# A recommender tower with three product layers, from 32 half blocks of 1024 columns to 64 chunks of 512 columns

### Which function is being tuned?

```python
e = jnp.stack([tbl_f[ids[:, f]] for f in range(39)], axis=1)      # [2048, 39, 16]
x0 = xk = e
for idx, (W, b) in enumerate([(w0, b0), (w1, b1), (w2, b2)]):     # W: (39, 39 or 64, 128)
    z = jnp.einsum('bhd,bkd,hks->bsd', x0, xk, W) + b[None, :, None]
    z = jax.nn.relu(z)
    if idx != 2:
        xk = z[:, :64, :]
        direct.append(z[:, 64:, :])
    else:
        direct.append(z)
z = jnp.sum(jnp.concatenate(direct, axis=1), axis=-1)             # [2048, 256]
h = jnp.concatenate([z, dense_ctx], axis=1)
h = jnp.maximum(h @ W_top1 + b_top1, 0.0)
h = jnp.maximum(h @ W_top2 + b_top2, 0.0)
y = h @ W_top3
```

### What was edited?

The kernel is rewritten around chunks of 32 samples with all 16 dimensions (512 columns, one bank), 64 of them. Phases go (0,c), (2,c-1), (1,c); the loop holds eight chunks, and a section before and one behind it the other eight. Tiles go in groups of two (1024 columns); a group is whole, shared (high part by ScalarE, low part by GpSimd) or own (product in PSUM, high part by ScalarE, low part by VectorE). Layer 0 has 3 whole and 4 split tiles, layers 1 and 2 have 10 and 10. Layer 0's first operand is copied to PSUM by ScalarE. x0_rep becomes a ring of 32 tiles of 512 columns, so that its transfers have rows of 2 KB. Gathers are dealt out over all of GpSimd's low parts, ids are loaded by the SyncE queue, the reduction over the 16 dimensions is one instruction per chunk, and the dense layers run once per 256 samples.

```diff
-BLOCKS = BATCH // ROWS
-HALF = DIM // 2 * ROWS
+COLS = 512
+SAMPLES = COLS // DIM
+CHUNKS = BATCH // SAMPLES
+STEPS = 8
+LOOPS = CHUNKS // STEPS - 1
-SPLIT = {0: (1, 3), 1: (1, 2, 4, 6, 7, 9, 10, 11, 13, 14, 15, 18),
-         2: (1, 2, 4, 7, 9, 10, 12, 13, 15, 17, 18, 19)}
-VECTOR_LOWS = {(0, A): (), (0, B): (1,), (1, A): (1, 2, 7, 11, 13, 15), (1, B): (7, 13, 14),
-               (2, A): (4, 7, 13, 18), (2, B): (2, 7, 13, 18)}
-P_RING, HI_RING = 6, 4
+GROUPS = {
+    0: [((LAST_0, SHORT_0), OWN), ((0, 1), SHARED), ((2, 3), WHOLE), ((4,), WHOLE)],
+    1: [((0, 1), SHARED), ((2, 3), WHOLE), ((4, 5), SHARED), ((6, 7), WHOLE), ((8, 9), SHARED),
+        ((10, 11), WHOLE), ((12, 13), SHARED), ((18, 19), OWN), ((14, 15), WHOLE), ((16, 17), WHOLE)],
+}
+GROUPS[2] = GROUPS[1]
+ORDER = {
+    0: [(0, "high"), (1, "high"), (0, "low"), (2, "whole"), (1, "low"), (3, "whole")],
+    1: [(0, "high"), (1, "whole"), (0, "low"), (2, "high"), (3, "whole"), (2, "low"),
+        (4, "high"), (5, "whole"), (4, "low"), (6, "high"), (7, "high"), (6, "low"),
+        (8, "whole"), (7, "low"), (9, "whole")],
+}
+P_RING, HI_RING = 8, 4
+def steps_of(chunks):
+    return [x for c in chunks for x in ((0, c), (2, c - 1), (1, c))]
...
-        acc = ctx.enter_context(nc.psum_tensor("acc", [128, 2, HALF], f32))
-        x1 = ctx.enter_context(nc.psum_tensor("x1", [128, HALF], f32))
-        x2 = ctx.enter_context(nc.psum_tensor("x2", [128, HALF], f32))
+        acc = ctx.enter_context(nc.psum_tensor("acc", [128, 2, COLS], f32))
+        x1 = ctx.enter_context(nc.psum_tensor("x1", [128, COLS], f32))
+        x2 = ctx.enter_context(nc.psum_tensor("x2", [128, COLS], f32))
+        own_prod = ctx.enter_context(nc.psum_tensor("own_prod", [128, 2, COLS], f32))
+        spare = ctx.enter_context(nc.psum_tensor("spare", [128, 2, COLS], f32))
+        own, own_last = x1, spare[:, 0, :]
...
+            with pool.Fori(0, LOOPS) as j:
+                lows = [g for g in LOOP.groups if g.kind == SHARED]
+                for r in range(2):
+                    part = lows[len(lows) // 2 * r:len(lows) // 2 * (r + 1)]
+                    for k, g in enumerate(part):
+                        low_part(LOOP, g, Counts(LOOP, j))
+                        if k == 0:
+                            pool.wait_ge(ids_loaded[r], 16 * (j + 2))
+                            pool.wait_ge(turned_ready, TURNS * (2 * j + 1 + r))
+                        for f in range(FIELDS * k // len(part), FIELDS * (k + 1) // len(part)):
+                            gather(f, r)
...
+            def low_part(section, g, before):                          # VectorE, own groups
+                dve.wait_ge(hi_ready, before.splits + g.s + 1)
+                nc.vector.tensor_tensor(prod_lo[:, p, :], own_prod[:, 0, :], prod_hi[:, hi, :].bitcast(f32),
+                                        ALU.subtract)
+                nc.vector.tensor_tensor(prod_hi[at, hi + 1, :], own_prod[at, 1, :],
+                                        prod_hi[at, hi + 1, :].bitcast(f32),
...
+                        x = (x1, x2)[p.layer - 1][:]                   # own or own_last in layer 0
+                        to = own_prod[:] if g.kind == OWN else prod[:, slot:slot + n, :]
+                        nc.vector.tensor_tensor(to, x.unsqueeze(1).to_broadcast([128, n, COLS]), operand,
+                                                ALU.mult).then_inc(prod_ready, 1)
+                        if g.i in LOW_AFTER[p.layer]:
+                            low_part(section, p.groups[LOW_AFTER[p.layer][g.i]], before)
...
+                        elif part == "high":
+                            pe.wait_ge(hi_ready, before.splits + g.s + 1)
+                            for i, t in enumerate(g.tiles):
+                                if g.kind == OWN and i == 1:
+                                    if p.layer > 0:
+                                        last = nc.tensor.matmul(z, w_lo[0:KEPT, k, :], prod_hi[0:KEPT, hi + 1, :], ...)
+                                    continue
+                                nc.tensor.matmul(z, w_hi[:, k, :], prod_hi[:, hi + i, :], ...)
+                                last = nc.tensor.matmul(z, w_lo[:, k, :], prod_hi[:, hi + i, :], ...)
```

More of the change, by code:

```diff
@@ L65 @@
-RELOADED = {SHORT_0: 0, LAST_0: 1, OWN_LAST: 2}
-PAIR_SLOTS = 5
-P_RING, HI_RING = 6, 4
[L68 to L96, removed]
@@ L99 @@
-class Section:
[L107 to L162, removed]
@@ L165 @@
[L165 to L168, removed]
+COLS = 512
+SAMPLES = COLS // DIM
+CHUNKS = BATCH // SAMPLES
+PER_BLOCK = ROWS // SAMPLES
+STEPS = 8
+LOOPS = CHUNKS // STEPS - 1
+TOP_ROWS = STEPS * SAMPLES
+CONTEXT, TOP1, TOP2 = 16, 512, 256
+WHOLE, SHARED, OWN = "whole", "shared", "own"
@@ new lines, with __init__, done_at @@
+ORDER[2] = ORDER[1]
+LOW_AFTER = {0: {1: 0}, 1: {8: 7}, 2: {8: 7}}
+REDUCE_AT = 7
+P_RING, HI_RING = 8, 4
+SPLIT = {layer: sorted(t for tiles, kind in GROUPS[layer] if kind != WHOLE for t in tiles) for layer in GROUPS}
+WHOLES = {layer: sorted(t for tiles, kind in GROUPS[layer] if kind == WHOLE for t in tiles) for layer in GROUPS}
+WHOLE_LIST = [(layer, t) for layer in GROUPS for t in WHOLES[layer]]
+SPLIT_LIST = [(layer, t) for layer in GROUPS for t in SPLIT[layer]]
+class Group:
+    def __init__(self, phase, i, n, s, shared, own):
+        self.phase, self.i, self.n = phase, i, n
+        self.tiles, self.kind = GROUPS[phase.layer][i]
+        self.s, self.shared, self.own = s, shared, own
+        self.at = {}
+    @property
+    def done_at(self):
+        return max(self.at.values())
@@ new lines, with __init__, find @@
+class Phase:
+    def __init__(self, layer, chunk, n):
+        self.layer, self.chunk, self.n = layer, chunk, n
+        self.groups, self.order = [], []
+class Section:
+    def __init__(self, phases):
+        self.phases = []
+        self.groups = []
+        s = shared = own = at = 0
+        for n, (layer, chunk) in enumerate(phases):
+            p = Phase(layer, chunk, n)
+            for i in range(len(GROUPS[layer])):
+                g = Group(p, i, len(self.groups), s, shared, own)
+                p.groups.append(g)
+                self.groups.append(g)
+                s += g.kind != WHOLE
+                shared += g.kind == SHARED
+                own += g.kind == OWN
+            for i, part in ORDER[layer]:
+                p.groups[i].at[part] = at
+                p.order.append((p.groups[i], part, at))
+                at += 1
+            self.phases.append(p)
+        self.splits, self.shared, self.own, self.steps = s, shared, own, at
+        self.split_groups = [g for g in self.groups if g.kind != WHOLE]
+    def find(self, layer, chunk):
+        return next(p for p in self.phases if (p.layer, p.chunk) == (layer, chunk))
@@ L171 @@
+def steps_of(chunks):
+    return [x for c in chunks for x in ((0, c), (2, c - 1), (1, c))]
+FIRST = Section([(0, 0), (1, 0)] + steps_of([1]))
+LOOP = Section(steps_of(range(2, 2 + STEPS)))
+LAST = Section(steps_of(range(2, STEPS)) + [(2, STEPS - 1)])
+assert len(LOOP.groups) % P_RING == 0 and LOOP.splits % HI_RING == 0
 class Counts:
@@ L176, in so_far, with p_slot, hi_slot, p_free @@
             return 0 if section is FIRST else j * of(LOOP) + of(FIRST)
-        self.units = so_far(lambda x: len(x.units))
         self.groups = so_far(lambda x: len(x.groups))
         self.splits = so_far(lambda x: x.splits)
-        self.pool_lows = so_far(lambda x: x.pool_lows)
-        self.vector_lows = so_far(lambda x: x.splits - x.pool_lows)
+        self.shared = so_far(lambda x: x.shared)
+        self.own = so_far(lambda x: x.own)
+        self.steps = so_far(lambda x: x.steps)
         self.phases = so_far(lambda x: len(x.phases))
[L183 to L190, removed]
+        self.chunk = 0 if section is FIRST else STEPS * j
+def p_slot(section, g):
+    return (g.n + (0 if section is FIRST else len(FIRST.groups))) % P_RING
+def hi_slot(section, g):
+    return (g.s + (0 if section is FIRST else FIRST.splits)) % HI_RING
+def p_free(section, g):
+    if g.n >= P_RING:
+        return section.groups[g.n - P_RING].done_at
+    return None if section is FIRST else LOOP.groups[g.n - P_RING].done_at - LOOP.steps
+def hi_free(section, g):
+    if g.s >= HI_RING:
+        return section.split_groups[g.s - HI_RING].done_at
+    return None if section is FIRST else LOOP.split_groups[g.s - HI_RING].done_at - LOOP.steps
+def x_slot(chunk, t):
+    return (TILES * chunk + t) % RING_X
 def build(nc, ids, tables, w0, w0_mirror, w12_whole, w12_split, bias0, bias1, bias2,
@@ L318, in load_pair_slot, with load_ids @@
-            def load_pair_slot(j, half, item, before):
+            for r in range(2):
+                sp.dma_start(ids_sb[:, r, :], ids[r * ROWS:(r + 1) * ROWS, :]).then_inc(ids_loaded[r], 16)
+            for dst, src in ((raw_direct, w0), (raw_mirror, w0_mirror),
+                             (raw[:, n_split_0:, :], w12_split), (w_whole[:, n_whole_0:, :], w12_whole)):
```

(166 more changed lines are left out.)

670 lines of the change are left out of this document (243 added, 427 removed).

### Where does the old version spend its time?

How to read it: one execution, slowest core, us unless ns; L and a number is a source line. 1 busy time by engine, 2 the same in 40 slices (tenths; PEclk the granted TensorE clock), 3 DMA queues, 4 the chain that set the end, 5 groups by cost and what they waited for, 6 DMA issues and landing times.

```text
span 2793.7 us, 31123 instructions
## 1 busy us (share of the span) xinstructions
PE 2510.5 (90%) x8256; PEld 1497.3 (54%) x8256; DVE 2586.6 (93%) x2043; ACT 1192.8 (43%) x1233; POOL 1927.4 (69%) x1092
## 2 busy tenths in 40 slices
PE   0689999999899999999999999999989999999997
PEld 0355556555455555556556555555555555555654
DVE  1589999999999999999999999999999999999995
ACT  0244444444444444444444444444444444444442
POOL 5678587775868768587776868768587775855442
PEclk9899999999999999999999999999999999999998
DMA  2987777878678886778877778887777888777870
GB/s 88 232 198 176 174 181 184 204 174 176 169 161 206 191 166 170 172 179 203 205 166 180 174 164 203 195 181 174 173 180 179 206 180 175 173 164 190 197 161 0
DMA packets 158179, 490.58 MB, mean 176 GB/s; under 512 B 29568, under 2 KB 40192, under 8 KB 157904
## 3 DMA queue, kind: packets, MB, share of 16 engines
q1 hardware_dynamic: 135376, 484.87, 71.9%
q0 software_dynamic: 20480, 5.47, 3.1%
q10 hardware_dynamic: 2304, 0.01, 0.0%
HBM read 480.02 MB, written 10.23 MB: 175 GB/s over the span
## 4 chain that ended last, share of the span: by engine, by line
POOL 38%; issue 32%; DVE 13%; PE 10%; DMA 4%; ACT 1%; DVEq 0%; POOLq 0%; SPq 0%; ACTq 0%
POOL prod_lo L419 20%; POOL emb L411 17%; DVE prod L552 10%; PE acc L756 9%; DMA emb<-tbl,ids_sb 3%; DVE prod_lo L490 1%; DVE part_sums L499 1%; DMA pair_shift<-x_dram 1%; DVE prod_hi L490 1%; DMA x_rep<-x_dram 0%; ACT prod_hi L648 0%; POOL ids_sb L408 0%; PE acc L711 0%; PE acc L703 0%; PE acc L701 0%
## 5 line engine op out<-in xcount | busy, mean ns | idle before, releaser
L419 POOL TENSOR_TENSOR prod_lo<-prod,prod_hi 128x1024 fp32r<-128x1024 f32 x448 | 1120.2, 2504 | 628.0 <-ACT prod_hi L648 623.4
L552 DVE TENSOR_TENSOR prod<-x,x_rep 128x1024 f32<-128x1024 f32 (+1 forms) x1280 | 1488.0, 1211 | 52.3 <-PE acc L756 24.1
L648 ACT CAST prod_hi<-prod 128x1024 fp32r<-128x1024 f32 (+1 forms) x832 | 871.9, 1048 | 1397.4 <-DVE prod L552 1302.5
L756 PE MATMUL acc<-prod,w_whole 128*128 128x512 f32 x2688 | 1275.6, 607 | 19.8 <-DVE prod L552 19.8
L411 POOL DMA_INDIRECT emb<-tbl,ids_sb x624 | 797.6, 1278 | 143.2 <-issue 129.4
L756 PE MATMUL acc<-prod_hi,w_hi 128*128 128x512 f32 (+1 forms) x1664 | 711.2, 512 | 79.7 <-DVE prod_hi L490 79.5
L756 PEld LDWEIGHTS acc<-prod,w_whole 128*128 128x128 f32 x2688 | 521.5, 195 | 478.3 <-issue 414.7
L756 PE MATMUL acc<-prod_lo,w_hi 128*128 128x512 f32 x1472 | 482.6, 409 | 103.4 <-POOL prod_lo L419 58.1
L756 PE MATMUL acc<-prod_hi,w_lo 128*128 128x512 f32 (+1 forms) x1600 | 509.5, 400 | 0.0
L756 PEld LDWEIGHTS acc<-prod_hi,w_hi 128*128 128x128 f32 (+1 forms) x1664 | 307.1, 191 | 363.7 <-issue 215.6
L490 DVE TENSOR_TENSOR prod_lo<-prod,prod_hi 128x1024 fp32r<-128x1024 f32 x288 | 459.3, 1595 | 31.1 <-ACT prod_hi L648 31.0
(11 more groups left out here) (29 smaller groups left out, 426.8 us busy)
## 6 DMA issues: line engine op xcount, KB each, us to landing
x_rep<-x_dram SPq DMA_DIRECT2D x576, 512.0 KB, 14.4
pair_shift<-x_dram SPq DMA_DIRECT2D x224, 512.0 KB, 9.2
x_rep<-x_dram SPq DMA_DIRECT2D x96, 256.0 KB, 14.2
pair_rep<-x_dram SPq DMA_DIRECT2D x32, 512.0 KB, 13.4
emb<-tbl,ids_sb POOLq DMA_INDIRECT x624
x_dram<-direct SPq DMA_DIRECT2D x32, 312.0 KB
x_rep<-x_dram SPq DMA_DIRECT2D x32, 128.0 KB
pair_shift<-x_dram SPq DMA_DIRECT2D x32, 128.0 KB
```

The lines of the kernel that those rows point to most:

```text
L419: nc.gpsimd.tensor_tensor(prod_lo[:, slot, :], prod[:, slot, :], prod_hi[:, section.hi_slot(u), :].bitcast(f32), ALU.subtract).then_inc(po ...
L552: nc.vector.tensor_tensor(to, *operands, ALU.mult).then_inc(prod_ready, 1)
L648: nc.scalar.copy(hi[at, :], p[at, :]).then_inc(hi_ready, 1)
L756: last = nc.tensor.matmul(acc[:, slot, cols], w[0:rows, k, :], p[0:rows, ring, cols], start=first and i == 0, stop=last_unit and i == len( ...
```

### How long did it take before?

| | before |
|---|---|
| time, median of 3 | 2801.2 us (2801.14 to 2801.68) |
| span of the profiled execution | 2793.7 us |
| VectorE (DVE) busy | 2586.6 us, 93% |
| TensorE (PE) busy | 2510.5 us, 90% |
| GpSimd (POOL) busy | 1927.4 us, 69% |
| ScalarE (ACT) busy | 1192.8 us, 43% |
| TensorE busy in the first 80 us | 8.04 us |
| DMA moved | 490.58 MB, 176 GB/s on average |

### What was predicted before the run?

It took GpSimd (36.3 us per chunk) and TensorE (35.4 us) to bound the changed kernel. With about one microsecond of waits, 37.5 us times 64 chunks (2400 us), plus 95 us start and 20 us end, gave 2515 us, range 2420 to 2650.

### What happened to the run time?

Faster: a run takes 5.9% less time than it did.

The changed kernel takes 2636.65 us (median of four runs, 2632.66 to 2638.0) beside 2801.44 us before: a ratio of 0.941 with a 95% interval of 0.9396 to 0.9423, 165 us less.

The account below looks back on a forecast made before the run.

Parts of the forecast that it names:

- the limits behind VectorE: After the change, VectorE's gain is cut off by GpSimd (36.3 us per chunk) and TensorE (35.4 us).
- What bounds the kernel before: VectorE: Kernel before: VectorE fullest at 93% of the span, with 459 us of low parts at 1.6 us per 1024 columns.
- VectorE per chunk, 34.3 us: Per 512 columns: 23.5 products 28.5 us, own low parts 3.9 us, a reduction 1.9 us; 40.4 us before.
- GpSimd per chunk, 36.3 us: Nine shared low parts at 2.4 us and 9.75 gathers at 1.28 us, each with 0.23 us idle ahead.
- TensorE per chunk, 35.4 us: 92 passes in whole tiles at 0.215 us and 68 in split ones at 0.23 us.
- The sum, 37.5 us per chunk: Chunk time: the engines' limit plus about one microsecond of waits; 64 chunks make 2400 us.
- one microsecond of waits: Per chunk: short waits at each phase 2 for its x2, and a gather ahead of a low part.
- Start and end: Outside the chunks: about 95 us of start (39 gathers, turning, first loads) and 20 us of end.
- The transfers: DMA queue: some 237,000 packets of 2 KB at half of 237 ns fit easily, about 1760 us.
- the 200 ns that would have made the kernel slower: DMA queue: at 200 ns per 2 KB packet, loads alone need 2960 us; slower overall had chance 0.06.

### Why was the prediction right, and where its steps were off?

The prediction said 2515 us, between 2420 and 2650 us, faster with 0.92. The kernel took 2636.65 us: the direction is right and the range holds the time, 13 us below its upper end. It names the PSUM operands and the limits behind VectorE, but not what the PSUM operands were worth, and two of its errors offset each other, as told below.

**The main cause.** The kernel got faster because no VectorE instruction has two SBUF inputs any more, so that none is held up by a low part of GpSimd. With only that taken back the kernel took 2779.8 us beside 2790.3 us for the kernel before on the same chip (ratio 0.996), where the full change has 0.941: 5.5 of the 5.9 points. VectorE was busy for 2405 us there and 2076 us in the changed kernel. Of its 192 low parts of 512 columns 117 met a low part of GpSimd that ran or soon began, and 114 of these were late; of the other 75 none was. With the operands in SBUF but GpSimd's low parts cut to 32 columns, VectorE was busy for 2074 us, its instructions were back at 0.69 and 1.22 us, and the kernel took 2615.5 us; with the same cut and the operands in PSUM it took 2586.6 us. So 29 us of the step's cost (143 us between the times as measured, 154 us by the ratios to the kernel before) stay without long low parts, and their cause was not found. The opposite test, PSUM operands put into the kernel before, was not made. The page "SBUF — State Buffer" of the Trainium skill states, under "Who interferes with whom", that a DVE instruction with two SBUF inputs contends with a GpSimd instruction that reads SBUF, and that one with at most one SBUF input, outside the 2-port modes that `tensor_tensor` does not have, does not. By that rule the traces agree on both counts: 0.69 us became up to 3.59 us beside low parts of 2.39 us, and the 1280 products with x in PSUM stayed within 1.194 to 1.226 us before.

**What bounds the kernel before: VectorE.** Right in effect, wrong in kind. The prediction took 1.6 us for the length of a low part of 1024 columns. The median was 1.214 us, as for a product with x in PSUM, and the rest was waiting that stands in the profile as busy time: 254 us of VectorE's 2586.6 us, in its low parts and layer 0's products. The prediction saw that the change gives every product a PSUM operand, and charged those correctly (1.21 us), but said nothing of waiting, and put the gain down to fewer low parts as much. That step missed. Fewer low parts on VectorE, with all the rest of the rewrite but without the PSUM operands, gave 0.4%, and all full low parts moved to GpSimd in the kernel before made it 8.7% slower.

**VectorE per chunk, 34.3 us.** It measured 2076 / 64 = 32.4 us. The six low parts of 512 columns were sized well (0.69 us, estimated 0.65); the reduction was too dear (1.2 us by the trace, 1.9 us predicted), and products in a row follow each other every 1.14 us, not every 1.21 us.

**GpSimd per chunk, 36.3 us.** This was the largest of the three engines' sums, and it was too high. With the idle time ahead of its gathers, which the 36.3 us include, GpSimd measured (1976.2 + 130.5) / 64 = 32.9 us. The low parts were right (2.39 us); the gathers fell from 1.28 to 0.96 us, which the prediction did not foresee. With nearly all gathers left out the kernel became only 44 to 55 us faster (by the ratios and by the times as measured).

**TensorE per chunk, 35.4 us.** Right for the three layers. The timeline after the change has eight whole and six split passes between two starts (start us, duration us, work; each matmul listed for a whole tile counts as two passes, for a split tile as one):

```profile
1218.08 1.88 PE L670 MATMUL acc<-prod,w_whole 128*128 128x512 f32 x4
1219.39 1.03 PE L694 MATMUL acc<-prod_lo,w_hi 128*128 128x512 f32 x2
...
1221.18 1.02 PE L670 MATMUL acc<-prod,w_whole 128*128 128x512 f32 x2
```

3.10 us, and 8 x 0.215 + 6 x 0.23 = 3.10 us. But the turning of gathered rows and the dense layers were left out of the sum. Their groups:

```profile
L643 PE MATMUL spare<-h,top_sb 128*128 128x256 f32 x128 | 31.3, 401 | 1.7 <-ACT h L545 1.7
L635 PE MATMUL spare<-context_sb,top1c_sb 16*128 16x256 f32 x64 | 24.3, 461 | 0.0
L633 PE MATMUL spare<-sums,top_sb 128*128 128x256 f32 x64 | 23.2, 446 | 2.0 <-DVE sums L450 2.0
L634 PE MATMUL spare<-sums,top_sb 128*128 128x256 f32 x64 | 20.4, 403 | 0.0
L624 PE MATMUL spare<-eye_sb,emb 128*78 128x128 f32 x128 | 17.5, 282 | 57.4 <-DMA emb<-tbl,ids_sb 57.4
L650 PE MATMUL spare<-h,top_sb 128*1 128x256 f32 x32 | 8.2, 378 | 0.9 <-ACT h L551 0.9
```

Their busy times add up to 125 us, but the durations of neighbouring matmuls overlap. From the start of each to the start of the next they took 88 us between 300 and 2500 us, 1.6 us per chunk, or 101 us in all: most of the miss of 122 us.

**The sum, 37.5 us per chunk.** From 300 to 2500 us the changed kernel ran 6821 of TensorE's matmuls, and with 7776 in 64 chunks a chunk took 39.2 us. Less 35.4 and 1.6 us that leaves 2.2 us in which TensorE waited. The prediction had added one microsecond of waits to GpSimd's 36.3 us, which lies 2.1 us above TensorE's 35.4 us. That this comes near the 39.2 us is in part luck: with GpSimd at its measured 32.9 us the same sum would have gone by TensorE's 35.4 us and one microsecond, an estimated 2445 us, 192 us short of the time. The waits lie partly where it put them, at a gather ahead of a low part. A start of TensorE in its timeline of the changed kernel shows such a case:

```profile
1208.08 0.50 PE L678 MATMUL acc<-prod_hi,w_lo 64*128 64x512 f32 x1
1209.56 0.74 PE L694 MATMUL acc<-prod_lo,w_hi 128*128 128x512 f32 x2 [0.99 <-POOL prod_lo L383]
```

GpSimd had started that low part at 1207.13 us, behind a gather of 0.96 us. Start and end come to 2636 - 64 x 39.2 = 127 us against 115 us.

**The transfers.** Right that they do not set the time: 2 KB packets took 123 ns each, far from the 200 ns that would have made the kernel slower. There were 272912 of them and not 237,000, so that they needed 2093 us of the sixteen engines' time instead of the predicted 1760 us, 79.4% of the span.

### What carries over to other kernels?

Ask for the shortest, median and longest of a group before its mean goes into a sum: here a mean of 1.6 us over a median of 1.21 us was a wait, and removing the wait was worth more than moving the work. If VectorE has two-input work beside a busy GpSimd that reads SBUF, give one input of each instruction to PSUM, even if this means smaller tiles to free the banks: here that was worth 143 us of 2780, though part of it (29 us) did not depend on GpSimd's long low parts. And count the small work of the engine that will be the fullest after the change (here turning and the dense layers, 1.6 us per chunk).

### What did the runs show that was not expected?

GpSimd's own instructions were longer too beside two-SBUF ones of VectorE: the gathers' mean was 1.28 us before, with medians of 0.96 us in both kernels, 0.96 us after the change, 1.09 us with only the operands taken back, 1.03 us with that and short low parts, and 0.96 us again with the change and short low parts. The gathers too are thus shorter when VectorE has no instruction with two SBUF inputs. After the first 60 us, 245 of 585 gathers of the kernel before took over 1.1 us, and each of the 245 ran beside such an instruction; in the changed kernel none of 585 took that long. GpSimd's low parts were held up as well: 94 of 448 took over 2.48 us before (up to 3.48 us), none of 576 after. So where the two meet, now one waits and now the other. Which part of a gather is held up was not tried. What it is worth is small by an estimate: taking the operands back made GpSimd busy for 83 us more (2058.9 beside 1976.2 us), and leaving out 525 us of gathers gave 44 to 55 us.

TensorE's granted clock was 0.977 of full speed on average before and 0.992 after. From 300 to 2500 us the trace of before has 18 stretches at the lower level (1.2 GHz, half of 2.4), the changed kernel none, and the one with the operands taken back 8. TensorE was busy 93% of that stretch before (2052.83 of 2200 us), 97% after (2142.00) and 93% with the operands taken back (2046.59). The share of busy time alone does not explain the clock, as 93% came with 18 such stretches in one kernel and 8 in the other. The 18 stretches last 71.7 us together, so that at half speed they cost the kernel before at most 36 us of the 165 us between the two kernels (an estimate, as if TensorE had worked throughout them). The 8 stretches last 27.3 us, at most 14 us of the 143 us. The clock's share was not measured apart.
